# Order of ScalarE and VectorE work in the second quad and at the start of pass B of a fused conditional einsum and LoRA FFN

### Which function is being tuned?

```
y     = einsum('bct,bcd->bdt', x, cond_w[cond])       # x: 64 x 64 x 1024
base  = einsum('bsi,oi->bso', y, W_org)               # 1024 x 1024
q     = einsum('bi,ki->bk', y.mean(axis=1), Wq)
coef  = softmax(einsum('bk,ek->be', q, lora_keys) / sqrt(128))
h     = einsum('bsi,eir->bser', y, lora_down)         # 8 experts, rank 64
delta = einsum('be,bser,ero->bso', coef, h, lora_up)
out   = x + base + delta
```

### What was edited?

Three things in the order of the instruction lists; no instruction is added or removed. In quad `q == 1` the second half of the spread copies goes ahead of the copy that makes the high part of the gate sums `z`. In the same quad the three y splits (high part on ScalarE, low part on VectorE) go from ahead of the last `scale_h` to places inside the lora stage, where quad 0 has them. In pass B, pair 0, the low part of P1 for pair 1 goes ahead of the low part of the table P3.

```diff
@@ ScalarE, pass A
                 if 1 <= q <= 4:
                     spread_w(2 * q - 2, 0)
+                if q == 1:
+
+                    spread_w(2 * q - 2, 1)
                 split_z(q)
                 if q == 0:
                     split_down(3)
-                if 1 <= q <= 4:
+                if 2 <= q <= 4:
                     spread_w(2 * q - 2, 1)
...
                 if more:
-                    if q > 0:
+                    if q > 1:
                         split_y(n)
                         split_y(n + 2)
                         split_y(n + 4)
...
                 hi_block(j1, P2, 0, 1)
-                if q == 0:
+                if q < 2:
                     split_y(n)
                 take_r(j0, 3, P5, r4_ready)
                 hi_sum(j1, P5, 0)
-                if q == 0:
+                if q < 2:
                     split_y(n + 2)
                 take_r(j1, 2, P6, r2_ready)
                 hi_sum(j1, P7, 2)
-                if q == 0:
+                if q < 2:
                     split_y(n + 4)
@@ VectorE, pass A
-                if more and q > 0:
+                if more and q > 1:
                     split_y(n)
                     split_y(n + 2)
                     split_y(n + 4)
                 scale_h(q, 2)
                 scale_h(q, 3)
...
                 end_c22(j0)
-                if q == 0:
+                if q < 2:
                     split_y(n)
                 lo_block(j1, P2, 0, 1)
                 lo_sum(j1, P5, 0)
-                if q == 0:
+                if q < 2:
                     split_y(n + 2)
                     split_y(n + 4)
                 lo_sum(j1, P7, 2)
@@ VectorE, pass B
                 if p == 0:
                     take_b(p, 2, P6, b2_ready)
+                    b_lo_block(p + 1, P1, 0, 0)
                     split_t(P3, 8)
-                    b_lo_block(p + 1, P1, 0, 0)
```

### What did one profiled run look like?

The page is one execution under the profiler, slowest core; times in us unless marked ns, Lnnn a source line. Parts: engine busy times, 40 slices in busy tenths (PEclk is TensorE's granted clock), DMA queues, the critical chain, the costliest instruction groups (busy, mean ns, idle before and its releaser), DMA issues.

```text
span 709.0 us, 10597 instructions
## 1 busy us (share of the span) xinstructions
PE 700.6 (99%) x3345; PEld 587.1 (83%) x3345; DVE 504.0 (71%) x821; ACT 287.4 (41%) x584; POOL 127.0 (18%) x136
## 2 busy tenths in 40 slices
PE   8999999999999999999999999999999999999997
PEld 7887878888888888888888878888888888888876
DVE  4998596685765874655756997668767677776774
ACT  4566666855757642532624722222112222221220
POOL 3310000100100000000000043232332333323360
PEclk9999999999999999999999999999999999999999
DMA  8993393673853934432444836666667776766732
GB/s 240 317 347 125 101 307 137 189 227 128 248 189 120 281 120 120 137 129 62 149 149 146 337 122 188 218 217 217 223 215 238 237 238 223 237 206 213 272 113 89
DMA packets 97049, 137.80 MB, mean 194 GB/s; under 512 B 14810, under 2 KB 66018, under 8 KB 94178
## 3 DMA queue, kind: packets, MB, share of 16 engines
q1 hardware_dynamic: 96976, 137.12, 59.6%
q10 hardware_dynamic: 18, 0.00, 0.0%
HBM read 81.53 MB, written 55.57 MB: 193 GB/s over the span
## 4 chain that ended last, share of the span: by engine, by line
PE 83%; DVE 7%; issue 4%; DMA 2%; SPq 2%; ACT 2%; DVEq 0%; ACTq 0%
PE x_ps L1473 23%; PE w_ps L1473 17%; PE x_ps L1429 11%; PE h_ps L1395 9%; PE x_ps L1395 9%; PE w_ps L1429 8%; PE y_ps L1354 5%; DMA up_raw<-in_L_ffn_lora_up_dram 1%; DMA x_sb<-in_x_dram 1%; SPq L340 1%; DVE ysum L892 1%; DVE tu_l L876 1%; DVE tb_l L876 1%; ACT st L605 1%; DVE blk L879 1%
## 5 line engine op out<-in xcount | busy, mean ns | idle before, releaser
L558 POOL TENSOR_TENSOR blk<-blk,blkx 128x512 f32<-128x512 f32 x60 | 94.1, 1570 | 274.9 <-DVE blk L879 204.7
L879 DVE TENSOR_TENSOR blk<-w_ps,blk 128x512 f32<-128x512 f32 x96 | 66.1, 688 | 67.0 <-PE w_ps L1429 31.0
L1473 PE MATMUL x_ps<-tb_h,ba_h 128*128 128x512 f32 x256 | 100.0, 391 | 0.8 <-DVE ba_l L876 0.4
L1473 PE MATMUL x_ps<-tb_l,ba_h 128*128 128x512 f32 x256 | 99.6, 389 | 0.0
L1473 PE MATMUL x_ps<-tb_h,ba_l 128*128 128x512 f32 x256 | 99.6, 389 | 0.0
L605 ACT ACTIVATE ba_h<-bs 128x512 fp32r<-128x512 f32 x64 | 38.1, 625 | 124.6 <-DVE bs L876 124.6
L1473 PE MATMUL w_ps<-tb_h,ba_h 128*128 128x512 f32 x192 | 74.9, 390 | 0.0
L1473 PE MATMUL w_ps<-tb_l,ba_h 128*128 128x512 f32 x192 | 74.7, 389 | 0.0
L1473 PE MATMUL w_ps<-tb_h,ba_l 128*128 128x512 f32 x192 | 74.7, 389 | 0.0
L544 POOL COPY cws<-table 64x64 f32 x60 | 20.3, 338 | 287.1 <-PE y_ps L1354 274.9
L605 ACT ACTIVATE ba_h<-yb 128x512 fp32r<-128x512 f32 x48 | 28.4, 621 | 103.1 <-DMA yb<-y_dram 103.1
(11 more groups left out here) (103 smaller groups left out, 1406.2 us busy)
## 6 DMA issues: line engine op xcount, KB each, us to landing
y_dram<-y_full SPq DMA_DIRECT2D x64, 256.0 KB, 3.7
yb<-y_dram SPq DMA_DIRECT2D x32, 512.0 KB, 7.2
out_dram<-blk SPq DMA_DIRECT2D x64, 256.0 KB, 3.9
x_sb<-in_x_dram SPq DMA_DIRECT2D x31, 512.0 KB, 5.3
blkx<-in_x_dram SPq DMA_DIRECT2D x30, 512.0 KB, 7.0
r_dram<-blk SPq DMA_DIRECT2D x56, 256.0 KB, 2.4
blk<-r_dram SPq DMA_DIRECT2D x14, 1024.0 KB, 6.6
t_dram<-st SPq DMA_DIRECT2D x16, 448.0 KB, 5.2
```

The costliest lines, as they stand in the source:

```text
L558: pool.tensor_tensor(blk[p % 3][:, b, :], blk[p % 3][:, b, :], blkx[:, h, n, :], ALU.add).then_inc(x_added, 1)
L879: nc.vector.tensor_tensor(dst, a, b, ALU.add).then_inc(done, 1)
L1473: mm = nc.tensor.matmul(bank, ba[s][n][:, k, :], tb[w][n][:, k, :], start=(first and k == 0 and i == 0), stop=(k == 3 and i == 2), skip_gr ...
```

### What were the times without the change?

| | |
|---|---|
| median of 3 runs | 710.55 us (710.32 to 710.64) |
| the profiled execution | 710.81 us, span 709.0 us |
| TensorE matmul busy | 700.6 us (99%) |
| VectorE busy | 504.0 us (71%) |
| ScalarE busy | 287.4 us (41%) |
| GpSimd busy | 127.0 us (18%) |
| chain that ended last | TensorE 83%, VectorE 7%, issue 4%, DMA 2% |
| granted TensorE clock | full in all 40 slices |

### What did the forecast say?

TensorE, 99% busy, was taken to bound the kernel. Gains of 0.4 (y wait), 1.5 (P2's low part) and 0 (pass B) sum to 1.9 us, taking 710.55 to 708.65 us, range 708.1 to 709.6.

### What happened to the run time?

About level: a run takes 0.21% less time than it did.

The changed kernel takes 708.73 us (median of 15) against 710.55 us for the kernel before: 1.8 us less. The ratio, over all fast runs of both and not of the two medians alone (which give 0.9974), is 0.9979, 95% interval 0.9970 to 0.9987: clear of the noise, and by this interval 0.9 to 2.1 us less. The forecast was 708.65 us.

What follows compares the result with a forecast made beforehand.

Steps and rivals of the forecast that it cites:

- TensorE bounds the kernel, only its standstills can be won: Whole kernel: TensorE is 99% busy, so only the moments in which it stands still can be won.
- The y wait goes, 0.4 us: Second quad: eight spread copies in ScalarE's idle 3.14 us bring the y copies 3 us earlier, removing TensorE's 0.4 us wait.
- The wait for the low part of P2's gates goes, 1.5 us: Second quad, first three lora products: 5.6 us against 4.1 undisturbed, so the wait with its restart, 1.5 us, is won.
- What removes that wait: Second quad: without three low y splits, 1.93 us, the last scale_h ends near 95.1, P2's low part near 97, wanted 99.2.
- The moved splits find room in the lora stage: Second quad's lora stage: takes 1.9 us more VectorE and 1.9 more ScalarE work, low parts still 1 us early or more.
- The strongest way to a slower kernel: Lora stage: moved splits delay low parts and evictions, 1.9 + 1.9 us showing in full, 712.5 us; slower had chance 0.04.
- Pass B wins nothing: Pass B, pair 1: P1's low part comes 2 us earlier, but VectorE's gapless queue gives the 0.4 us back; counted 0.

### Why was the prediction right, and where its account was not?

**The main cause.** The gain of 1.8 us between the medians (0.9979 of the time before over all runs, 0.9970 to 0.9987) comes from the eight spread copies that ScalarE now makes while it would stand idle for 3.14 us ahead of the high part of the gate sums. They were in front of the y copies and of all that ScalarE does later in that quad. VectorE stood idle for those y copies as well, 3.84 us before and 0.19 us after, so its whole list came 3.3 us earlier too. With the spread copies moved alone the kernel took 708.54 us against 710.42 us (0.9973, interval 0.9964 to 0.9982), and its second quad was 48.12 us long, as in the full change (48.13 us; before 49.93). The other two parts of the change add nothing that the traces show.

**TensorE bounds the kernel, only its standstills can be won: right.** From the third quad to product P6 of pair 1 in pass B the kernel before, the full change and each of its three parts alone took 307.35 to 307.37 us. The two waits that went, 0.4 and 1.0 us, and the slower matmuls behind them make up the 1.8 us.

**The y wait goes, 0.4 us: right, a little too small.** The h stage of the second quad became 0.55 us shorter (29.54 to 28.99 us), the wait and a slower first product after it. With the spread copies moved alone it was 28.99 us as well, with the y splits moved alone 29.53.

**The wait for the low part of P2's gates goes, 1.5 us: right in kind, too large.** P2 is the third product of the lora stage, which fell from 20.39 to 19.13 us, 1.26 us. The forecast took the begin of the first three products from the timeline and their end, and the undisturbed length, from the chain, and the times of these two views differ by about 0.2 us; with both ends from the timeline they took 5.43 us before and 4.17 after, a difference of 1.26.

**What removes that wait: the step that failed.** The forecast gave these 1.5 us to the three moved splits, 1.93 us of VectorE ahead of the last `scale_h`. It had also seen that the spread copies bring the y copies 3 us forward, and did not follow this into VectorE's list, where the y sums wait for them. Its own figures show the gap: 1.93 us off the list bring the end of the last `scale_h` from 98.9 to 97.0 us and not to the 95.1 that it stated, a time that only the 3.3 us of the spread copies make possible. With the spread copies moved and the splits left in place, the last scaled h was done at 94.82 us and P2's low part at 96.12, wanted at 97.85. With the splits moved alone the low part was in time as well (96.90, wanted at 97.74), but the kernel took 709.36 us (0.9989, 0.9980 to 0.9998): the y wait stayed, and 0.3 us came back because an eviction waited 1.12 us of ScalarE's time for the store of W_org's sums. The two parts overlap: the splits would win 0.97 us alone and win nothing beside the spread copies.

**The moved splits find room in the lora stage: right.** That stage took 19.13 us with them and 19.14 us with the splits left where they were, and TensorE waited for nothing in it. The strongest way to a slower kernel did not come about.

**Pass B wins nothing: right, with the reason given.** The low part of P1 of pair 1 came 2 us earlier and the wait of 0.4 us ahead of its product went, but 0.6 us appeared at the third product after it, P2 of the same pair, which already before started as soon as its low part was there (done at 420.99, started at 421.13 us). The swap alone took 1.0002 of the time before (0.9993 to 1.0011). VectorE's list there has no idle time in the profile, and a swap inside it leaves its end where it was. What a shorter list is worth was seen by narrowing GpSimd's four adds of x in pair 0 to 8 of 512 columns, which leaves most of x out of that pair's output: three VectorE operations lost 3.6 us together, the wait ahead of P2 and the later start of P6 went, and the stretch up to P6 became 1.03 us shorter, 1.31 us with P6 itself. The expectation said 1.2 us; P6 of the pair then starts as soon as TensorE is free.

**The sum.** 0.55 + 1.26 + 0 = 1.81 us against 0.4 + 1.5 + 0 in the forecast, and 1.8 us between the medians. That it came out so near is in part luck: one term was too small and one too large, and a part of the change had been given credit for what another part does.

### What carries over to other kernels?

When one change moves several things, ask of each whether the others leave it anything to do: follow an engine's earlier finish through the semaphores into the lists of the others before giving a gain to a second part. A wait that goes by swapping two operations on an engine without gaps only moves: look for the next operation that the bottleneck needs from that list, and see whether it has moved too. Here only less time in that list helped, and what another engine did to its durations was part of that time.

### What did the runs show of the hardware?

GpSimd's adds stretch VectorE's operations, and are stretched by them. A 128x512 subtraction of two SBUF operands took 1.42 us where a 128x512 add of GpSimd had started 0.44 us in front of it, and 0.68 us where the add had 8 columns; a sum took 1.78 and 0.69 us. In both cases VectorE's operation ended about 0.55 us after the add (timeline of GpSimd in the changed kernel):

```profile
406.37 1.30 POOL L558 TENSOR_TENSOR blk<-blk,blkx 128x512 f32<-128x512 f32 x1 [91.08 <-DVE blk L882]
413.10 3.27 POOL L558 TENSOR_TENSOR blk<-blk,blkx 128x512 f32<-128x512 f32 x1 [5.43 <-DVE blk L882]
```

The other way round, GpSimd's add of 8 columns took 0.20 us alone and 2.18 us where it started inside VectorE's subtraction of 2048 columns (2.28 us):

```profile
405.01 0.20 POOL L559 TENSOR_TENSOR blk<-blk,blkx 128x8 f32<-128x8 f32 x1 [91.07 <-DVE blk L883]
411.01 2.18 POOL L559 TENSOR_TENSOR blk<-blk,blkx 128x8 f32<-128x8 f32 x1 [5.79 <-DVE blk L883]
```

(timeline of GpSimd in the run with narrow adds). It ended when the subtraction ended, near 413.1 us. The Trainium skill, GPSIMD Engine Reference, section Key points, says that GpSimd shares its SBUF interfaces with VectorE, with contention for VectorE instructions that have two SBUF inputs. These runs agree: all of the lengthened ones named here have two SBUF inputs, and both engines pay.

The opening, which no edit touched, varied by 1.7 us, nearly as much as the whole effect: the second quad began between 65.3 and 67.0 us in the six traces, so a gain of 1.8 us was to be read from the length of stretches and from medians of many executions, not from two spans.
